# Four staging buffers for the output weights, and U of the next sequence in two halves in the normalising step

### What is the reference?

```python
h = orig_W[x] + where(x in ids, delta_table[x], 0)          # embedding with trained rows
h = h + mamba(layernorm(h))                                  # state-space layer, D = 2048, N = 16
h = h + ffn(layernorm(h))                                    # 64 experts of rank 8, the best 16 chosen

def mamba(z):
    u, gate = split(z @ W_in.T)                              # 1024 -> 2 * 2048
    u = silu(causal_conv4(u) + conv_b)
    dt, B, C = rmsnorm of the parts of (u @ Wx.T)            # 64 + 16 + 16
    delta = softplus(dt @ Wdt.T + dt_bias)
    state = exp(delta * A) * state + delta * u * B           # a scan over the 512 positions
    y = sum_n(state * C) + u * D_param
    return (y * silu(gate)) @ W_out.T                        # 2048 -> 1024
```

### Which lines change?

The output weights go through four staging buffers, the two of before and the buffers h0 and h1; the loads of the second tile's gate and y are issued behind the weight loads, and the first load into h0 waits until all chunks are taken. In the normalising step the product U is made in two halves, ahead of groups 2 and 4, where it was made in one piece ahead of group 2; the convolution moves from group 3 to group 5, and ScalarE makes the exponentials of group 7 ahead of the copy of U. In the embedding and the experts four semaphores are merged into others, and `mask` is defined further up. In the diff, what is left out is that renaming's second half and the removed declarations.

```diff
@@ -400,6 +398,17 @@
             dve.tensor_scalar(row_of[:], row_f[:], 0.0, float(VOCAB - 1), ALU.max, ALU.min).then_inc(chain, 1)
             dve.wait_ge(chain, 4)
 
+            links = itertools.count(10)
+
+            def mask(i):
+                s, link = i % 2, next(links)
+                if i >= 2:
+                    dve.wait_ge(tab_mm, i - 1)
+                dve.tensor_tensor(diff[:, s], ids_row[:, P * i:P * i + P],
+                                  id_col[:, 0:1].to_broadcast([N_IDS, P]), ALU.bitwise_xor).then_inc(chain, 1)
+                dve.wait_ge(chain, link)
+                dve.tensor_scalar(hit[:, s], diff[:, s], 0, None, ALU.is_equal).then_inc(hit_ok, 1)
+
             def find_row(i):
                 dve.tensor_copy(row[:, i % TT], row_of[:, i:i + 1]).then_inc(row_ok, 1)
 
...
@@ -439,15 +439,17 @@
                 dve.tensor_tensor(h0[:, s], gather[:, i % TT], p_tab[:, :], ALU.add).then_inc(h0_ok, 1)
                 dve.wait_ge(h0_ok, i + 1)
                 for c in range(2):
-                    dve.bn_stats(stat[:, s, 6 * c:6 * c + 6], h0[:, s, 512 * c:512 * c + 512]).then_inc(stats_ok, 1)
-                dve.wait_ge(stats_ok, 2 * i + 2)
+                    link = next(links)
+                    dve.bn_stats(stat[:, s, 6 * c:6 * c + 6], h0[:, s, 512 * c:512 * c + 512]).then_inc(chain, 1)
+                dve.wait_ge(chain, link)
                 dve.bn_aggr(mv[:, s], stat[:, s]).then_inc(mv_ok, 1)
 
             def norm(i):
                 s = i % 2
                 dve.wait_ge(std_ok, i + 1)
-                dve.reciprocal(rstd[:, s], std[:, s]).then_inc(rstd_ok, 1)
-                dve.wait_ge(rstd_ok, i + 1)
+                link = next(links)
+                dve.reciprocal(rstd[:, s], std[:, s]).then_inc(chain, 1)
+                dve.wait_ge(chain, link)
                 dve.tensor_scalar(xln[:, s], h0[:, s], mv[:, s, 0:1], rstd[:, s, 0:1],
                                   ALU.subtract, ALU.mult).then_inc(xln_ok, 1)
 
...
@@ -943,7 +945,7 @@
                 pi = ps + LEAD
                 q = 2 * ps + s
                 x_b = b + 2 if turn or close else b + 1
-                u_at, conv_at, gate_at = (2, 3, (6, 7)) if norm else (0, 1, (4, 5))
+                u_at, conv_at, gate_at = ((2, 4), 5, (6, 7)) if norm else ((0, 0), 1, (4, 5))
 
                 def inputs_ready():
                     pe.wait_ge(w_ld[s], 32 * (ps + 1) if b == 0 else weights_in(ps))
@@ -958,11 +960,13 @@
                 for j in range(NG):
                     if j == 0 and nxt and norm:
                         dt_product(*after(s, ps), b)
-                    if make_u and j == u_at:
+                    if make_u and j == u_at[0]:
                         inputs_ready()
                         if norm:
                             pe.wait_ge(norm_ok, link(b + 1, ROOT))
-                        in_mm(s, 0, range(KH), u_mm, x_b=x_b)
+                        in_mm(s, 0, range(KH // 2), u_mm)
+                    if make_u and j == u_at[1]:
+                        in_mm(s, 0, range(KH // 2, KH), u_mm, x_b=x_b)
                     if j == gate_at[0]:
                         if make_u:
                             pe.wait_ge(un_ok, 2 * pi + s + 2)
@@ -1112,10 +1116,10 @@
                 if nxt:
                     soft_part(*after(s, ps))
                 exps(q, s, 6)
+                if norm:
+                    exps(q, s, 7)
                 if make_u and norm:
                     keep_raw(s, pi, q)
-                if norm:
-                    exps(q, s, 7)
                 if make_u:
                     silu_conv(s, pi, q)
                     nc.scalar.preload_act_table_set(LOG_EXP)
@@ -1252,11 +1256,14 @@
         h0 = m.sb("h0", [P, H])
         h1 = m.sb("h1", [P, H])
         ys = (y_hl, y_hl2)
+
+        stage = (wo[:, 0], wo[:, 1], h0[:], h1[:])
+        NS = len(stage)
         p_o = [m.ps(f"p_o{i}", [P, H]) for i in range(2)]
         bstat = m.sb("bstat", [P, 12])
         mv = m.sb("mv", [P, 2])
 
-        wo_ld = m.sems("wo_ld", 2)
+        wo_ld = m.sems("wo_ld", 4)
         whi_ok = m.sem("whi_ok")
         wlo_ok = m.sem("wlo_ok")
         y_ld = m.sems("y_ld", 2)
@@ -1299,10 +1306,18 @@
 
             load(0, 0)
             for k in range(DT):
-                if k >= 2:
-                    sp.wait_ge(wlo_ok, k - 1)
-                sp.dma_start(wo[:, k % 2], io["wo"][:, k, :]).then_inc(wo_ld[k % 2], 16)
-            run_tiles(sp, tile)
+                if k >= NS:
+                    sp.wait_ge(wlo_ok, k - NS + 1)
+                sp.dma_start(stage[k % NS], io["wo"][:, k, :]).then_inc(wo_ld[k % NS], 16)
+            load(0, 1)
+            sp.wait_ge(wlo_ok, DT)
+            for t in range(TT):
+                tile(0, t, lambda v: v > 1)
+            with sp.Fori(1, BATCH - 1) as b:
+                for t in range(TT):
+                    tile(b, t, lambda v: True)
+            for t in range(TT):
+                tile(BATCH - 1, t, lambda v: v < TT)
             sp.wait_ge(h1_st, 16 * (BATCH * TT + 1))
 
         @block.tensor
@@ -1346,8 +1361,8 @@
 
             high(0, 0, 0)
             for k in range(DT):
-                act.wait_ge(wo_ld[k % 2], 16 * (k // 2 + 1))
-                nc.scalar.copy(wo_hl[:, 0, k, :], wo[:, k % 2]).then_inc(whi_ok, 1)
+                act.wait_ge(wo_ld[k % NS], 16 * (k // NS + 1))
+                nc.scalar.copy(wo_hl[:, 0, k, :], stage[k % NS]).then_inc(whi_ok, 1)
             with act.Fori(0, BATCH - 1) as b:
                 tiles(b)
             tiles(BATCH - 1, last=True)
@@ -1390,7 +1405,7 @@
             low(0, 0, 0)
             for k in range(DT):
                 dve.wait_ge(whi_ok, k + 1)
-                dve.tensor_tensor(wo_hl[:, 1, k, :], wo[:, k % 2], wo_hl[:, 0, k, :], ALU.subtract).then_inc(wlo_ok, 1)
+                dve.tensor_tensor(wo_hl[:, 1, k, :], stage[k % NS], wo_hl[:, 0, k, :], ALU.subtract).then_inc(wlo_ok, 1)
             with dve.Fori(0, BATCH - 1) as b:
                 tiles(b)
             tiles(BATCH - 1, last=True)
...
```

More of the change, by code:

```diff
@@ L1 @@
+import itertools
 from contextlib import ExitStack
@@ L147, in first_phase @@
         h0_ok = m.sem("h0_ok")
-        stats_ok = m.sem("stats_ok")
         mv_ok = m.sem("mv_ok")
         std_ok = m.sem("std_ok")
-        rstd_ok = m.sem("rstd_ok")
         xln_ok = m.sem("xln_ok")
@@ L156, in first_phase @@
         lo_ok = m.sem("lo_ok")
-        diff_ok = m.sem("diff_ok")
         h0_st = m.sems("h0_st", 2)
@@ L421, in _ @@
             dve.tensor_scalar(table[:], p_tab[0:N_IDS, :], first[:, 1:2], None, ALU.mult).then_inc(table_ok, 1)
[L423 to L430, removed]
             def token(i):
@@ L1658, in _ @@
             dve.wait_ge(std_ok, 1)
-            dve.reciprocal(rstd[:], std[:]).then_inc(rstd_ok, 1)
-            dve.wait_ge(rstd_ok, 1)
+            dve.reciprocal(rstd[:], std[:]).then_inc(std_ok, 1)
+            dve.wait_ge(std_ok, 2)
             def norm(b, v, begin=False):
```

### Where does the old version spend its time?

How to read it: one execution, slowest core, us unless ns; L and a number is a source line. 1 busy time by engine, 2 the same in 40 slices (tenths; PEclk the granted TensorE clock), 3 DMA queues, 4 the chain that set the end, 5 groups by cost and what they waited for, 6 DMA issues and landing times. The chain is left out here.

```text
span 4951.3 us, 70458 instructions
## 1 busy us (share of the span) xinstructions
PE 4524.4 (91%) x22732; PEld 3495.4 (71%) x22732; DVE 4041.7 (82%) x3218; ACT 2701.0 (55%) x4809; POOL 3222.6 (65%) x1444
## 2 busy tenths in 40 slices
PE   8968889999999999999999999987775999998999
PEld 3446667777777777677777767766564888887998
DVE  6869999999999999999999999999994333334554
ACT  3456676777777777677667767765553111111111
POOL 1148998999999999899999989999991000000000
PEclk9989999999999999999999999988887999998999
DMA  8974456336434533633543463363345455452221
GB/s 272 323 281 149 152 178 241 134 128 241 143 129 172 202 128 131 242 129 131 195 178 130 156 222 127 141 242 132 112 161 157 138 142 152 141 140 98 76 85 68
DMA packets 375304, 804.50 MB, mean 162 GB/s; under 512 B 63243, under 2 KB 205227, under 8 KB 353612
## 3 DMA queue, kind: packets, MB, share of 16 engines
q1 hardware_dynamic: 365964, 769.40, 45.4%
q0 software_dynamic: 4608, 16.78, 1.1%
q10 hardware_dynamic: 4608, 16.78, 0.8%
HBM read 583.16 MB, written 219.69 MB: 162 GB/s over the span
## 5 line engine op out<-in xcount | busy, mean ns | idle before, releaser
L824 POOL TENSOR_TENSOR ssm_db<-ssm_du,ssm_b_all 128x1024 f32<-128x1024 f32 x1024 | 2425.1, 2403 | 27.2 <-POOL ssm_du L838 19.3
L1173 DVE TENSOR_TENSOR_SCAN ssm_da<-ssm_da,ssm_db 128x1024 f32<-128x1024 f32 x768 | 1753.7, 2283 | 12.1 <-ACT ssm_da L1026 7.4
L870 PE MATMUL ssm_p_in<-xln_in,ssm_w 128*128 128x512 f32 x5712 | 1472.4, 411 | 39.4 <-DMA xln_in<-xln_scratch 21.2
L1026 ACT ACTIVATE ssm_da<-ssm_delta,ssm_par 128x511 f32<-128x511 f32 x2048 | 1328.2, 680 | 0.2 <-issue 0.2
L870 PEld LDWEIGHTS ssm_p_in<-xln_in,ssm_w 128*128 128x128 f32 x5712 | 1081.6, 193 | 311.6 <-issue 67.0
L889 PE MATMUL ssm_p_y<-ssm_ident,ssm_h 128*128 128x128 f32 x8192 | 1071.3, 282 | 160.2 <-POOL ssm_h L831 156.5
L889 PEld LDWEIGHTS ssm_p_y<-ssm_ident,ssm_h 128*128 128x128 f32 x8192 | 970.1, 146 | 323.3 <-POOL ssm_h L831 208.5
L1183 DVE TENSOR_TENSOR ssm_h<-ssm_da,ssm_c_all 128x1024 f32<-128x1024 f32 x768 | 940.4, 1224 | 50.7 <-PE ssm_p_y L889 24.6
L831 POOL TENSOR_TENSOR ssm_h<-ssm_h,ssm_c_all 128x1024 f32<-128x1024 f32 x256 | 619.9, 2421 | 202.6 <-DVE ssm_h L1173 202.6
L1322 PE MATMUL out_p_o<-out_wo_hl,out_y_hl 128*128 128x512 f32 x3072 | 708.2, 393 | 47.5 <-DVE out_wo_hl L1393 37.4
L1322 PEld LDWEIGHTS out_p_o<-out_wo_hl,out_y_hl 128*128 128x128 f32 x3072 | 581.0, 190 | 175.1 <-issue 32.6
(11 more groups left out here) (148 smaller groups left out, 3441.7 us busy)
## 6 DMA issues: line engine op xcount, KB each, us to landing
ssm_w<-w_scratch SPq DMA_DIRECT2D x112, 2048.0 KB, 8.1
xln_scratch<-emb_xhl SPq DMA_DIRECT2D x32, 1024.0 KB, 5.8
ssm_u<-u_scratch SPq DMA_DIRECT2D x128, 256.0 KB, 2.9
ssm_b_all<-bc_scratch SPq DMA_DIRECT2D x64, 512.0 KB, 7.4
ssm_c_all<-bc_scratch SPq DMA_DIRECT2D x64, 512.0 KB, 10.2
ssm_taps<-in_taps SPq DMA_DIRECT2D x128, 256.0 KB, 8.2
w_scratch<-ssm_w SPq DMA_DIRECT2D x16, 2048.0 KB, 8.5
y_scratch<-ssm_y SPq DMA_DIRECT2D x128, 256.0 KB, 3.1
```

Source lines behind the costliest of these rows:

```text
L824: pool.tensor_tensor(db[:, j % DR], du[:, s:s + 1, :].to_broadcast([P, G, L]), b_all[:, G * j:G * j + G, :], ALU.mult).then_inc(db_ok, 1)
L870: mm = pe.matmul(bank[:].rearrange("p (t n) -> p t n", t=TT), w[:, s, a, at:at + P], xln[:, :, c, k, :], start=(k == 0 and n_ == 0), stop= ...
L1026: a = nc.scalar.activation(da[:, j % 2, n_, 1:L], delta[:, s, 1:L], ACT.Exp, scale=par[:, s, G * j + n_:G * j + n_ + 1])
L1173: dve.tensor_tensor_scan(at.rearrange("p n l -> p (n l)"), da[:, j % 2].rearrange("p n l -> p (n l)"), db[:, j % DR].rearrange("p n l -> p ...
```

### What were the times without the change?

| what | value |
|---|---|
| time, median of 3 runs | 4950.56 us (4942.81 to 4953.15) |
| the profiled execution: its own time, its span | 4953.12 us, 4951.3 us |
| PE busy | 4524.4 us, 91% |
| DVE busy | 4041.7 us, 82% |
| ACT busy | 2701.0 us, 55% |
| POOL busy | 3222.6 us, 65% |
| mean granted TensorE clock | 0.965 of full speed |

### What happened to the run time?

The kernel now needs 0.57% less time.

| | before | changed |
|---|---|---|
| time, median of 4 runs | 4951.7 us (4942.81 to 4953.15) | 4921.11 us (4919.31 to 4935.52) |
| the profiled execution: its own time, its span | 4953.12 us, 4951.3 us | 4935.52 us, 4933.7 us |

The ratio is 0.9943, with a 95% interval of 0.9931 to 0.9954: 28 us faster (23 to 34). The execution that was profiled is the slowest of the changed kernel's four; the other three took 4919.31 to 4922.15 us.

A forecast was written before the change was run, and what follows sets the result against it. The supply of weight chunks was taken to bound the output projection's first tile, and TensorE everything from tile 1 on. 4950.6 - 21 (output projection) - 4 (normalising steps) = 4925.6, so 4926 us, range 4912 to 4937.

The forecast's parts named there:

- The first tile is bound by the round trip of a staging buffer, and four buffers give 21 us: Output projection: chunks through four buffers come every 1.7 us, not 3.07, the last rounded at 3784; 21 us gained.
- Tile 1 starts 14 us behind the last chunk, as before, and from there TensorE is the bound: Output projection: tile 1 keeps its 14 us behind the last rounding; TensorE then bounds, so the 21 us reach the end.
- The range, 4912 to 4937: Whole kernel: upper end from a slower load queue, lower end from normalising steps that recover more; middle 4926 us.
- a queue that gives 13 us and not 21: Output projection, the range's upper end: the load queue lets the four buffers gain only 13 us; 4937 us.
- 3 us more in each of six normalising steps: Normalising step, the range's lower end: each step recovers about 3 us more than forecast; 4912 us.
- In the normalising step the waits on h go and come back as a wait of the next step's first scan, behind SiLU: Normalising step: waits on h go, but VectorE mostly waits instead for exponentials issued after SiLU; 0.7 us per step left.
- A shorter second half of U makes that step worth 0.7 us, six times, 4 us: Normalising step: the second half of U, 4.25 us now, gets shorter; 0.7 us per step in six steps, 4 us.
- The 4.7 us that the forecast set against its 0.7: Normalising step: the gain per step that the forecast rejected, expecting VectorE to wait for ScalarE's exponentials instead.
- The merged semaphores give 0: Embedding: the renamed semaphores order the same instructions, so they give 0.

### Why was the prediction right, and where it was mis-sized?

The change was forecast to bring 25 us (4926 us, range 4912 to 4937). It measured 4921.11 us, 28 us less than before by the ratio (23 to 34). The main cause is the supply of output weights: with the four staging buffers alone the kernel was 22 us faster (15 to 29). A chunk of weights came every 1.77 us, where it had taken 3.07.

- **The first tile is bound by the round trip of a staging buffer, and four buffers give 21 us.** Right, in mechanism and size. The forecast took 6.1 us of round trip over four buffers as the best case, 2 us a chunk as the worst, and 1.7 us as the likeliest; the trace has 1.77 us, and 20.6 us less between the first product and tile 1. With three buffers a chunk took 2.21 us and the stretch was 13.2 us shorter than before, between two buffers and four.
- **Tile 1 starts 14 us behind the last chunk, as before, and from there TensorE is the bound, so that the gain reaches the end.** Right: 3802.23 less 3788.39 is 13.8 us. At the first product of the experts the changed trace is 17.3 us ahead of the one before (4485.95 for 4503.29), at tile 1 17.05 and at the end 17.6. Nothing was given back.
- **The range, 4912 to 4937.** Its ends don't come out of the terms named for them: a queue that gives 13 us and not 21 makes 4934, and 3 us more in each of six normalising steps make 4908. The measured time lies inside that range as well.
- **In the normalising step the waits on h go and come back as a wait of the next step's first scan, behind SiLU.** Right. That scan waited 4.07 to 5.88 us for ScalarE in the five later sequences of the changed trace. In the one boundary that the forecast read it came 0.74 us earlier against the delta addition (14.61 to 13.87 us), for 0.7 forecast. The agreement is partly luck: in that step TensorE's granted clock had fallen to 0.50 for a time before, and stayed full in the changed trace.
- **A shorter second half of U makes that step worth 0.7 us, six times, 4 us.** The term that was mis-sized, by half as the middle value goes. With this part alone the kernel was 8 us faster (3 to 12), which 4 us lie inside; the traces say 1.75 us in each of five later sequences and nothing in the first. The step missing in the forecast was the clock. It took the second half of U, 4.25 us, as a length that a new order would shorten; those 4.25 us ran at a granted clock of 0.68 of full speed, and at full clock the same products take 3.0 us. (The 4.7 us that the forecast set against its 0.7 stand in no row; the two waits for TensorE in that boundary are 1.50 and 3.08 us.) TensorE was made to wait less ahead of them (21.2 us in six waits for the second half of xln before, 0.2 after, with 20.6 us more of waiting for h over the whole phase). Over the normalising step and the two behind it the clock stayed full in 4 of 20 stretches with U in one piece and in 9 of 15 with U in halves. Where it stayed full, both take the same, 83.4 and 83.3 us; where it fell, 86.6 and 85.7. So most of this part's gain goes with the clock falling less often and for less time (5.7 us in a stretch where it fell, for 6.4), some of it in the two steps behind (26.47 and 26.61 us before, 25.93 and 25.88 with U in halves), which the forecast left out. What the new order changes is TensorE's longest wait early in the step: it was 3.0 us or more in 14 of 20 steps with U in one piece and in 6 of 20 in halves, and the clock fell in all of these 20. That no run varied the wait by itself leaves this link an inference from the 40 steps.
- **The exponentials of group 7 ahead of the copy.** The forecast gave them no term of their own, rightly: ScalarE's order alone changed nothing (ratio 0.9999, 0.9989 to 1.0008), and the products moved without it kept the 1.75 us a sequence (84.27 us for the three steps, 84.30 with both).
- **The merged semaphores give 0.** Not tried by themselves. They were in the kernel with the four buffers alone, whose 22 us agree with the 19.6 us that its trace shows in the output projection, and not in the one with the normalising step alone; nothing points to a share of theirs.

### What carries over to other kernels?

Where a stream goes through a few buffers, the time per chunk is the round trip of a buffer over their number, as long as the DMA engines have room (share 0.93 with four buffers here, 0.60 with two). Read the round trip from two roundings of the same buffer, divide, and take a little more, as it grows with the loads in flight (7.1 us for 6.1 here). Buffers that have no use yet at that point, as h0 and h1 here, cost nothing that the traces show.

A few microseconds that are read from one stretch should first be compared at the same granted clock. Here the same code took 83.3 or 87.9 us over three steps, which is more than the change under study was worth there. Taking VectorE's new wait for ScalarE away brought 1.2 us a sequence where the clock stayed full (82.1 for 83.3 us), and nothing in the measured time, as the clock was lower (0.9653 for 0.9670 over ten executions each).

### What did the runs show of the hardware?

**A VectorE subtraction that waits for three GpSimd instructions.** While weights are split in the first sequence, VectorE subtracts two SBUF tiles 32 times. The shortest take 1.20 us; beside GpSimd they mostly took 2.5, and three took 7.1 to 7.2 in the changed trace. Here is one of the three, VectorE's row and then GpSimd's of the same time, changed kernel:

```profile
447.49 7.21 DVE L1209 TENSOR_TENSOR ssm_w<-ssm_raw_w,ssm_w 128x1024 fp32r<-128x1024 f32 x1
```

```profile
441.86 9.44 POOL L826 TENSOR_TENSOR ssm_db<-ssm_du,ssm_b_all 128x1024 f32<-128x1024 f32 x4
451.24 2.37 POOL L833 TENSOR_TENSOR ssm_h<-ssm_h,ssm_c_all 128x1024 f32<-128x1024 f32 x1
```

and the same subtraction before, with GpSimd's rows:

```profile
447.40 2.52 DVE L1205 TENSOR_TENSOR ssm_w<-ssm_raw_w,ssm_w 128x1024 fp32r<-128x1024 f32 x1
```

```profile
444.13 8.01 POOL L824 TENSOR_TENSOR ssm_db<-ssm_du,ssm_b_all 128x1024 f32<-128x1024 f32 x3
452.10 2.36 POOL L831 TENSOR_TENSOR ssm_h<-ssm_h,ssm_c_all 128x1024 f32<-128x1024 f32 x1
```

Before, the subtraction takes 1.3 us more than 1.20, about what the GpSimd instruction in work still needed, and GpSimd's three take 8.01 us, where three in the changed trace take 7.08 (four in 9.44): it seems to have waited too. In the changed trace VectorE ends at 454.7, 1.1 us behind the end of the last of GpSimd's row of instructions at 453.6, and GpSimd's rows don't get longer. It is 4.7 us more each, three times, 14 us. That execution is 13 to 16 us longer than the other three; those were not traced, so that this is the whole difference isn't shown (their granted clock is also a little higher, 0.968 and 0.969 for 0.967). Of the eight kernels' traces three have instances of 7.2 us (three, one and one), and one has an instance of 4.8; kernels with U in halves and in one piece are among them, so it seems to go with the execution. The Trainium skill's page "SBUF — State Buffer", section "Who interferes with whom", states that a VectorE instruction with two SBUF inputs contends with a GpSimd instruction that reads SBUF, that the port pair they share is an exclusive lock, and that the order of issue decides who blocks. The wait of 1.3 us agrees. That VectorE can also lose to the two GpSimd instructions behind the one in work is what these rows add.

The subtraction for dt at the end of the normalising step takes 1.84 us in the later sequences of the changed kernel and 0.67 before. It now falls on a time in which GpSimd is busy, so this may be the same contention.

**TensorE's clock in the two kinds of normalising step.** In the kernel with the normalising step's part alone, the next step's first scan waited about 4.1 us in three sequences and 6.1 to 6.7 in two. In the slowest TensorE idles 3.31 us ahead of group 3, and then runs at half its clock; in a fast one it idles 1.76 us and keeps its clock. In the other slow one it idles 1.76 us as well, and its clock falls all the same, so the length of that wait alone doesn't always decide. (Timeline of TensorE, the slowest one and then the fast one:)

```profile
2015.92 1.97 PE L889 MATMUL ssm_p_y<-ssm_ident,ssm_h 128*128 128x128 f32 x8 [3.31 <-POOL ssm_h L831]
2017.54 4.83 PE L870 MATMUL ssm_p_in<-xln_in,ssm_w 128*128 128x512 f32 x12
...
2436.97 1.09 PE L889 MATMUL ssm_p_y<-ssm_ident,ssm_h 128*128 128x128 f32 x8 [1.76 <-POOL ssm_h L831]
2437.82 2.98 PE L870 MATMUL ssm_p_in<-xln_in,ssm_w 128*128 128x512 f32 x12
```

The granted clock over the two stretches (columns: stretch; us; busy of TensorE, its weight loads, VectorE, ScalarE, GpSimd; granted clock; DMA share; GB/s):

```profile
2015.90:2022.30 6.40, 6.38 (x21) 5.36 (x22) 6.33 (x5) 1.39 (x3) 5.90 (x3) 0.57 0.90 334
...
2436.90:2440.70 3.80, 3.73 (x21) 3.20 (x22) 3.77 (x3) 1.40 (x3) 3.72 (x4) 1.00 0.83 259
```

The second half of U takes 4.83 us for 2.98, 1.85 of the 2.6 us by which the first scan waits longer. The clock was 0.50, the 1.2 GHz level, from the start of the slow stretch, and full, 2.4 GHz, again before its end (the mean is 0.57). The Trainium skill's page "TensorE: Matmul & The Clock Gate", section "What's actually happening", states that the array has just these two clocks and that recent activity decides between them; the trace agrees. So what the normalising step costs depends on whether a gap of TensorE costs its clock: 31.6 and 31.7 us where the clock stayed full in it (U in one piece and in halves, 5 and 9 steps), 33.6 and 33.9 where it fell (15 and 6 steps).
